# Attention scores from split float32r terms, two heads at a time in the two 64-row halves of the array

**Profile.** The page is one execution under the profiler, slowest core; times in us unless marked ns, Lnnn a source line. Parts: engine busy times, 40 slices in busy tenths (PEclk is TensorE's granted clock), DMA queues, the critical chain, the costliest instruction groups (busy, mean ns, idle before and its releaser), DMA issues.

```text
span 588.8 us, 11089 instructions
## 1 busy us (share of the span) xinstructions
PE 541.2 (92%) x3776; PEld 498.1 (85%) x3776; DVE 364.0 (62%) x872; ACT 382.7 (65%) x1020; POOL 133.0 (23%) x129
## 2 busy tenths in 40 slices
PE   4978998999999989999999889998999888879997
PEld 3966887898889878989898889898989777779996
DVE  5603448756875686668756865678557998752220
ACT  4444687777676767676777666767676876734331
POOL 5512322222222222221322212222212344000000
PEclk9997999999999999999999989999999999979999
DMA  9664511051005200510051005110510300000001
GB/s 229 126 117 134 107 15 14 2 109 26 3 6 104 28 3 3 109 19 9 1 108 22 8 4 108 14 14 1 108 16 14 94 2 1 1 1 28 14 27 40
DMA packets 28194, 26.34 MB, mean 45 GB/s; under 512 B 6605, under 2 KB 26900, under 8 KB 27924
## 3 DMA queue, kind: packets, MB, share of 16 engines
q1 hardware_dynamic: 27994, 25.53, 21.0%
q10 hardware_dynamic: 144, 0.07, 0.1%
HBM read 8.29 MB, written 2.36 MB: 18 GB/s over the span
## 4 chain that ended last, share of the span: by engine, by line
issue 50%; PE 23%; POOL 13%; DVE 9%; DMA 2%; ACT 2%; SPq 1%; POOLq 0%; DVEq 0%; ACTq 0%
POOL P L459 12%; PE bank L920 8%; PE bank L1091 5%; DVE OT L581 4%; PE bank L1031 2%; DVE negmax L767 1%; PE bank L933 1%; DMA K<-in_val_rel 1%; PE bank L898 1%; POOL h_sb L444 1%; PE bank L943 1%; PE bank L1002 1%; PE bank L1011 1%; DVE PT_lo L137 1%; DMA P<-in_pe 1%
## 5 line engine op out<-in xcount | busy, mean ns | idle before, releaser
L459 POOL TENSOR_TENSOR P<-P,rden 128x512 f32<-128x512 f32 x96 | 99.8, 1040 | 343.2 <-DVE rden L772 343.2
L581 DVE TENSOR_TENSOR OT<-bank,OT 64x225 f32<-64x225 f32 (+2 forms) x224 | 102.3, 457 | 54.8 <-PE bank L967 50.6
L933 PE MATMUL bank<-K,Q 96*128 96x256 f32 x384 | 104.7, 396 | 5.8 <-ACT P L615 5.8
L624 ACT ACTIVATE PT_hi<-bank 128x512 fp32r<-128x512 f32 x96 | 57.4, 597 | 75.9 <-PE bank L943 75.6
L615 ACT ACTIVATE P<-bank,negmax 128x256 f32<-128x256 f32 x192 | 88.3, 465 | 9.3 <-DVE negmax L767 8.0
L767 DVE TENSOR_REDUCE negmax<-bank 128x2 f32<-128x512 f32 x96 | 66.2, 689 | 31.4 <-PE bank L933 28.9
L933 PEld LDWEIGHTS bank<-K,Q 96*128 96x128 f32 x384 | 68.3, 195 | 14.5 <-ACT P L615 8.2
L632 ACT ACTIVATE WT<-bank 32x256 fp32r<-32x256 f32 x192 | 72.1, 376 | 11.5 <-PE bank L958 1.7
L943 PE MATMUL bank<-ident,P 128*128 128x128 f32 x384 | 59.9, 279 | 11.4 <-POOL P L459 11.4
L943 PEld LDWEIGHTS bank<-ident,P 128*128 128x128 f32 x384 | 47.3, 143 | 26.3 <-POOL P L459 17.9
L137 DVE TENSOR_TENSOR PT_lo<-bank,PT_hi 128x512 fp32r<-128x512 f32 x96 | 64.8, 675 | 5.7 <-ACT PT_hi L624 5.6
(11 more groups left out here) (93 smaller groups left out, 963.3 us busy)
## 6 DMA issues: line engine op xcount, KB each, us to landing
K<-k_pair SPq DMA_DIRECT2D x16, 384.0 KB, 5.3
Q<-q_pair SPq DMA_DIRECT2D x16, 384.0 KB
Q<-k_pair SPq DMA_DIRECT2D x16, 96.0 KB
out<-OT SPq DMA_DIRECT2D x8, 192.0 KB, 1.9
Q<-k_pair SPq DMA_DIRECT2D x16, 90.0 KB
K<-in_val_rel SPq DMA_DIRECT2D x3, 264.0 KB, 7.8
K<-in_qkw SPq DMA_DIRECT2D x2, 384.0 KB, 6.8
K<-in_qkw SPq DMA_DIRECT2D x4, 192.0 KB, 6.8
```

What stands on the lines that cost most here:

```text
L459: pool.tensor_tensor(P[h % 3][:], P[h % 3][:], rden[:, h % 4, :].unsqueeze(2).to_broadcast([128, TC, S]), ALU.mult).then_inc(probs_scaled, 1)
L581: ins = eng.tensor_tensor(dst, src, dst, ALU.add)
L624: act.activation(PT_hi[h % 2][:], pt_bank[:, :].rearrange("p (k q) -> p k q", k=TC), ACT.Copy).then_inc(pt_hi_ready, 1)
L933: ins = mm(score_bank[h % 2][:, t * S:t * S + S], Q[b.par][:, h, t * 128:t * 128 + 128], K[b.par][0:AUG, h, :], start=True, stop=True)
```

**Starting point.**

| | before |
|---|---|
| device time, median of 3 | 592.53 us (585.52 to 593.25) |
| profiled execution: own time, span | 590.67 us, 588.8 us |
| PE busy | 541.2 us (92%), 3776 instructions |
| PEld busy | 498.1 us (85%) |
| VectorE busy | 364.0 us (62%) |
| ScalarE busy | 382.7 us (65%) |
| GpSimd busy | 133.0 us (23%) |
| DMA | 26.34 MB, 28194 packets |
| mean granted TensorE clock | 0.979 |

**Reference program.**

```python
h = h + attention(layernorm(h))                     # L0_attn_ref, B=8, N=256 tokens, D=192
qkv = (x @ qkv_w.T).reshape(b, n, 3, HEADS, HEAD_DIM).transpose(2, 0, 3, 1, 4)   # 12 heads of 64
q, k, v = (qkv[0], qkv[1], qkv[2])
attn = jnp.einsum('bhqd,bhkd->bhqk', q, k) * scale
r_p_k = tab_kv[iv] + tab_kh[ih]                     # key per pair of tokens: row offset + column offset
attn = attn + jnp.einsum('bhqd,qkd->bhqk', q, r_p_k) * scale
attn = jax.nn.softmax(attn, axis=-1)
out = jnp.einsum('bhqk,bhkd->bhqd', attn, v)
r_p_v = tab_vv[iv] + tab_vh[ih]
out = out + jnp.einsum('bhqk,qkd->bhqd', attn, r_p_v)
out = out.transpose(0, 2, 1, 3).reshape(b, n, QKV_DIM) @ proj_w.T + proj_b
```

**Change tried.** Queries and keys stay in the layout of head pairs (head 2r in partitions 0 to 63, head 2r+1 in 64 to 127) and are split in float32r: ScalarE writes the high part, VectorE the low part. The scores of two heads are computed together at even steps, as four terms (high by high, low by high, high by low, and the relative term), each term as one matmul of 64 contraction rows for the upper half and one for the lower, into two banks. The relative term has its own operand `rel`: 64 rows per head, 32 high and 32 low, against one-hot rows `key_hot_sb`. It is made by 12 DMAs per batch into `rel_whole` and six GpSimd operations. The DMAs of queries and keys are gone. The relative keys take three float32r matmuls in place of one float32 matmul, on tables laid out for a pair (34 and 30 output rows). The tokens 1 to 255 are stored in strips of 5 columns, and the order of the side tiles and of the operations on the other engines changes. `V_hi` carries the one-hot columns twice, so ScalarE writes two thirds of `WT` in one operation. Where the first loads land in memory changes too. The feed-forward block's arithmetic is the same.

```diff
@@ -23,15 +23,20 @@
 ROWS = (S - 1) // SIDE
 MAX_REL = 14
 REL = ROWS + SIDE
-AUG = DH + REL
+OUT = DH + 2 * REL
 NGRP = ROWS + SIDE
 VOCAB = 70
 EPS = 1e-5
 SCALE = DH ** -0.5
 RPT, CPT = 5, 5
+STRIP = CPT
+STRIPS = SIDE // STRIP
 R_TILES = [range(g, min(g + RPT, ROWS)) for g in range(0, ROWS, RPT)]
 C_TILES = [range(g, g + CPT) for g in range(0, SIDE, CPT)]
 RN, CN = PAIRS * SIDE, PAIRS * ROWS
+AW, BW = 2 * ROWS, 2 * SIDE
+A_COLS, B_COLS = (ROWS + 1) * AW, (SIDE + 1) * BW
+THIRDS = PAIRS // 2
 NTOK = S * B
 CHUNK = H * DH
 
...
@@ -46,27 +51,27 @@
     tail = lambda s, *tiles: put(s, *tiles) if with_tail else None
     front = lambda s, *tiles: put(s, *tiles) if with_front else None
     front(0, ("x", 0))
-    tail(0, ("c0", 0))
-    front(1, ("k", 0), ("k", 1))
-    tail(1, ("c0", 1))
-    front(2, ("k", 2), ("q", 0))
+    tail(0, ("c0", 0), ("c0", 1))
+    front(1, ("q", 0), ("q", 1))
+    front(2, ("q", 2))
     tail(2, ("c0", 2))
-    front(3, ("q", 1), ("q", 2))
+    front(2, ("v", 0))
     tail(3, ("r1", 0))
-    front(4, ("a", 0), ("a", 1))
+    front(3, ("a", 0), ("k", 0))
     tail(4, ("r1", 1), ("r1", 2))
-    front(5, ("a", 2), ("a", 3))
-    tail(5, ("r1", 3), ("c1", 0))
-    front(6, ("b", 0), ("b", 1))
-    tail(6, ("c1", 1))
-    tail(7, ("c1", 2))
-    front(7, ("b", 2))
+    front(4, ("a", 1), ("a", 2))
+    tail(5, ("r1", 3))
+    front(5, ("a", 3), ("b", 0), ("b", 1))
+    tail(6, ("c1", 0))
+    front(6, ("b", 2), ("v", 1))
+    tail(7, ("c1", 1), ("c1", 2))
+    front(7, ("k", 1))
     tail(8, ("o", 0))
-    front(8, ("v", 0), ("v", 1))
     tail(9, ("o", 1))
     put(9, ("r0", 0))
     put(10, ("r0", 1), ("r0", 2))
-    front(10, ("v", 2), ("v", 3))
+    front(10, ("v", 2))
+    front(11, ("k", 2), ("v", 3))
     put(11, ("r0", 3))
     return steps
...
+FIRST_FRONT = [[("x", 0)], [("q", 0), ("q", 1)], [("q", 2), ("k", 0)], [("k", 1), ("k", 2)], [("a", 0), ("a", 1)],
+               [("a", 2), ("a", 3)], [("b", 0), ("b", 1)], [("b", 2)], [("v", 0), ("v", 1)], [("v", 2), ("v", 3)]]
...
-FRONT_DMAS = 8
+FRONT_DMAS = 12
...
-ON_DVE = {"x", "v", "r0", "c0", "r1", "c1", "o"}
+ON_DVE = {"x", "q", "k", "v", "r0", "c0", "r1", "c1", "o"}
 
...
+def of_row(t, g):
+
+    return t[:, :, 1:S].rearrange("p r (v a j) -> p v a j r", v=STRIPS, j=STRIP)[:, :, g]
+
+
+def of_column(t, g):
+
+    return t[:, :, 1:S].rearrange("p r (v a j) -> p v j a r", v=STRIPS, j=STRIP)[:, g // STRIP, g % STRIP]
+
+
+def row_sums(G, n):
+
+    return G[:, 0:n * RN].rearrange("p (v q r) -> p v q r", v=STRIPS, r=PAIRS)
+
+
+def column_sums(G):
+
+    return G[:, 0:CPT * CN].rearrange("p (a j r) -> p j a r", j=STRIP, r=PAIRS)
+
+
+def rows_of(t, g):
+
+    return t[:, :, 1:S].rearrange("p r (v a j) -> p r v (a j)", v=STRIPS, j=STRIP)[:, :, :, STRIP * g[0]:STRIP * (g[-1] + 1)]
+
+
+def strip_of(t, j):
+
+    return t[:, :, 1 + j * STRIP * ROWS:1 + (j + 1) * STRIP * ROWS]
...
-        key_rel_sb = sb("key_rel_sb", [128, NGRP + 2, 64])
+        key_hi = sb("key_hi", [128, A_COLS + B_COLS], F32R)
+        key_lo = sb("key_lo", [128, A_COLS + B_COLS], F32R)
+        key_hot_sb = sb("key_hot_sb", [128, S], F32R)
+        in_low = sb("in_low", [128, 1])
...
-        q_pair = sb("q_pair", [128, PAIRS, S])
-        k_pair = sb("k_pair", [128, PAIRS, S])
-        a_stage, b_stage = k_pair[0:64], k_pair[64:128]
-        Q = [sb(f"Q{p}", [AUG, H, S]) for p in range(2)]
-        K = [sb(f"K{p}", [128, H, S]) for p in range(2)]
-        V_hi = [sb(f"V_hi{p}", [128, TC, H, AUG], F32R) for p in range(2)]
...
+        rel_stage = sb("rel_stage", [128, PAIRS, S])
+        a_stage, b_stage = rel_stage[0:AW], rel_stage[64:64 + BW]
+        rel_whole = sb("rel_whole", [128, PAIRS, S])
+        rel = sb("rel", [128, PAIRS, S], F32R)
+        q_hi[0] = sb("q_hi0", [128, PAIRS, S], F32R)
+        q_lo[0] = sb("q_lo0", [128, PAIRS, S], F32R)
+        k_hi = sb("k_hi", [128, PAIRS, S], F32R)
+        k_lo = sb("k_lo", [128, PAIRS, S], F32R)
+        V_hi = [sb(f"V_hi{p}", [128, TC, H, OUT], F32R) for p in range(2)]
...
             def place_front(b):
-                qk_used = known(b.at(H, -H))
-                ready = [known(b.at(n, n)) for n in (TILES["q"], 1, TILES["a"], TILES["b"])]
-                wait(sp, scores_ready, qk_used)
-                for src, dst, staged, n, sent in ((k_pair, K, k_ready, ready[1], k_sent),
...
-                    sp.wait_ge(staged, n)
-                    for e in range(2):
-                        sp.dma_start(dst[b.par][0:DH, e::2, :], src[64 * e:64 * e + 64, :, :]).then_inc(sent, 16)
-                if b.ahead:
-                    load_val_rel()
-                for src, kind, r0, parts, ev in ((a_stage, "a", DH, ((0, SIXTEEN), (SIXTEEN, ROWS)), ready[2]),
-                                                 (b_stage, "b", DH + ROWS, ((0, SIDE),), ready[3])):
-                    sp.wait_ge(moved[kind], ev)
+                wait(sp, rel_ready, b.at(THIRDS))
+                for src, kind, r0, n, parts in ((a_stage, "a", 0, ROWS, ((0, SIXTEEN), (SIXTEEN, ROWS))),
+                                                (b_stage, "b", ROWS, SIDE, ((0, SIDE),))):
+                    sp.wait_ge(moved[kind], b.at(TILES[kind], TILES[kind]))
                     for lo, hi in parts:
-                        for e in range(2):
-                            sp.dma_start(Q[b.par][r0 + lo:r0 + hi, e::2, :],
-                                         src[32 * e + lo:32 * e + hi, :, :]).then_inc(front_dma, 16)
+                        for quadrant in range(4):
+                            e, r = quadrant // 2, REL * quadrant + r0
+                            sp.dma_start(rel_whole[r + lo:r + hi, :, :],
+                                         src[n * e + lo:n * e + hi, :, :]).then_inc(front_dma, 16)
...
             for p in range(2):
                 for t in range(TC):
-                    pool.tensor_copy(V_hi[p][:, t, :, DH:AUG],
-                                     hot_sb[:, t, :].unsqueeze(1).to_broadcast([128, H, REL])).then_inc(hot_placed, 1)
-
+                    pool.tensor_copy(V_hi[p][:, t, :, DH:OUT].rearrange("p h (c f) -> p h c f", c=2),
+                                     hot_sb[:, t, :].unsqueeze(1).unsqueeze(1).to_broadcast([128, H, 2, REL])
+                                     ).then_inc(hot_placed, 1)
+
...
+            def place_rel(b, j):
+
+                if j == 0:
+                    pool.wait_ge(front_dma, b.at(16 * FRONT_DMAS, 16 * FRONT_DMAS))
+                wait(pool, scores_ready, b.at(H, 4 * j + 4 - H))
+                pairs = slice(2 * j, 2 * j + 2)
+                pool.tensor_tensor(rel[:, pairs, :], rel_whole[:, pairs, :],
+                                   in_low[:].unsqueeze(2).to_broadcast([128, 2, S]), ALU.mult).then_inc(rel_hi_ready, 1)
+                pool.wait_ge(rel_hi_ready, b.at(THIRDS, j + 1))
+                high_low(pool, rel[:, pairs, :], rel_whole[:, pairs, :], rel[:, pairs, :]).then_inc(rel_ready, 1)
...
                     scale(b, h)
                     if h == 1 and b.exists(1):
                         add_bias(b.after(1))
+                    if h >= H - THIRDS and b.exists(1):
+                        place_rel(b.after(1), h - (H - THIRDS))
...
-            if j == 0 and kind in ("q", "k"):
+            if j == 0 and kind == "q" and on_act:
+                wait(eng, scores_ready, b.at(H, -H))
+            if kind == "k" and on_act:
+                wait(eng, scores_ready, b.at(H, 4 * j + 4 - H))
+            if j == 0 and kind == "a":
                 wait(eng, front_dma, b.at(16 * FRONT_DMAS))
...
             if kind in ("q", "k"):
-                dst = {"q": q_pair, "k": k_pair}[kind]
-                ins = copy(dst[:, 2 * j:2 * j + 2, :], G[:, :].rearrange("p (r s) -> p r s", r=2),
-                           SCALE if kind == "q" else 1.0)
+                pairs = slice(2 * j, 2 * j + 2)
+                hi, lo = (q_hi[p], q_lo[p]) if kind == "q" else (k_hi, k_lo)
+                whole = G[:, :].rearrange("p (r s) -> p r s", r=2)
+                if on_act:
+                    if kind == "k":
+                        eng.wait_ge(t0_added["k"], b.at(TILES["k"], j + 1))
+                    copy(hi[:, pairs, :], whole, SCALE if kind == "q" else 1.0).then_inc(moved_hi[kind], 1)
+                    return
+                if kind == "k":
+                    first = whole[:, :, 0]
+                    eng.tensor_scalar(first, first, key_t0s[:, 0:1], None, ALU.add).then_inc(t0_added["k"], 1)
+                eng.wait_ge(moved_hi[kind], b.at(TILES[kind], j + 1))
+                if kind == "q":
+                    ins = eng.scalar_tensor_tensor(out=lo[:, pairs, :], in0=whole, scalar=SCALE,
+                                                   in1=hi[:, pairs, :].bitcast(F32), op0=ALU.mult, op1=ALU.subtract)
+                else:
+                    ins = high_low(eng, lo[:, pairs, :], whole, hi[:, pairs, :])
...
```

(166 more changed lines are left out.)

112 lines of the change are left out of this document (49 added, 63 removed).

**Forecast.** The prediction took TensorE to bound the kernel: 592.5 us, less 52 us of saved matmul work, plus 8 us given back for VectorE holding TensorE, made 548 us, with 524 to 577 us as the range.

**After the run.** Run time went up by 8.7%.

The changed kernel takes 642.07 us (median of 4, 638.97 to 644.05), the kernel before in the same comparison 591.35 us: ratio 1.087, 95% interval 1.081 to 1.093. It is slower, where 548 us was forecast. The profiled execution took 644.05 us, its span is 642.2 us.

What follows compares the result with a forecast made beforehand.

Steps and rivals of the forecast that it cites:

- the work on TensorE shrinks by 52 us: Scores and relative keys on TensorE: about 4 us and 2.5 us saved a batch, together 6.5 us, 52 us over eight.
- what leaves TensorE leaves the time, until VectorE comes near its own limit: Steady state: TensorE busy 58.5 and 56.6 of 60 us bounds the kernel, VectorE 42.5 and 39.8 us.
- The 8 us given back: VectorE, busy about 45 us of a 51 us batch: its maxima, reciprocals and evacuations sometimes hold TensorE, adding 8 us.
- The clock was taken as near 1.0: TensorE in 60 us of steady state before the change: granted clock near 1.0.
- The way to a slower kernel that was named: Array halves don't overlap, relative keys save nothing, VectorE delays TensorE: about 617 us; slower by over 2% had chance 0.05.
- a VectorE that delays TensorE: Part of the slower case: loaded VectorE delays TensorE, 5 us beside 0.4 us x 48 pairs.
- its 96 copies: ScalarE: the change removes 96 copies of 376 ns.

**Why the prediction was wrong.**

The main cause of the 51 us: TensorE waits for a chain of operations that goes back and forth between VectorE and ScalarE, and loses half its clock after such waits. The change put exponentials ahead of the copies of the transposed probabilities, on ScalarE, and gave VectorE 48 low parts of queries and keys with waits between it and ScalarE. With the copies first (on ScalarE as before the change, and on VectorE ahead of the maxima too) the kernel took 608 us, with the low parts left out of the computation 587 us, with both 569 us, against 642 us; and the exponentials ahead of the copies on ScalarE, as the only edit to the kernel before, took it from 591 to 654 us.

The sum over the traces says where the time is. Idle is TensorE's span less its busy time; "busy at half clock" is the part of the busy time that lies where the granted clock stood at half, summed over the trace; the work at full clock is the busy time less half of that.

| kernel (profiled run), us | span | idle | busy at half clock | work at full clock |
|---|---|---|---|---|
| before | 588.8 | 47.7 | 19.4 | 531.5 |
| changed | 642.2 | 103.4 | 128.7 | 474.5 |
| changed, copies first | 606.9 | 90.7 | 91.1 | 470.7 |
| changed, no low parts | 584.8 | 74.3 | 52.4 | 484.3 |
| changed, both | 570.6 | 69.8 | 53.8 | 473.9 |
| before, exponentials first | 652.4 | 86.4 | 63.2 | 534.4 |

The last column is an estimate: kernels with the same 4432 matmuls come out between 471 and 484 us.

Point by point:

- That the work on TensorE shrinks by 52 us was right: the table gives 57, and 47 to 61 with its scatter. Sixteen matmuls of two heads take 1.14 us in place of 1.81, two halves in each slot of 0.12 us. The relative keys' matmuls come every 0.061 us (51 of 90 columns) and 0.096 us (45 of 102 columns), 7.4 us a batch in place of 10.7.
- That "what leaves TensorE leaves the time, until VectorE comes near its own limit" is the step that failed. VectorE was busy 60% of the span (62% before), some 43.5 us of a batch of 64.6 us, further from its limit than before, and still held TensorE. The step read busy shares where the latency of a chain decides. In the kernel before, the copies stood first in ScalarE's step and TensorE had no wait for them among its rows; that this rested on the order was not seen, though the diff changes it.
- The 8 us given back for VectorE's chain holding TensorE is the term that was mis-sized. The idle time grew by 55.7 us and the half clock cost another 54.7 us (half of 128.7 less half of 19.4), 110.4 us in all; less 57.0 us of saved work that is the loss of 53.4 us between the two spans. Of the idle time 48.1 us is the wait for the low part of the transposed probabilities alone.
- The clock was taken as near 1.0 and left out of the sum. It fell after stretches with gaps mostly of 1.3 to 2.6 us, the longest 3.6 us: in one place of the changed kernel TensorE was busy for 4.2 us of 8 and then had half clock for 6.8 us. The Trainium skill (TensorE: Matmul & The Clock Gate, Part 1: The HAM clock gate) says that the clock follows how busy the engine has lately been; the trace agrees, with a mean of 0.891 where TensorE was busy 84% of the span against 0.979 at 92%. With the same number and shapes of matmuls it rose to 0.950 when VectorE's work on queries and keys and the waits that go with it were left out, so the half-array matmuls don't hold it down.
- The way to a slower kernel that was named (halves that don't overlap, 617 us) didn't come true; the one that did, a VectorE that delays TensorE, was given one subordinate clause and 5 us.
- GpSimd's six new operations a batch, which make the relative operand, were given no price. They run while VectorE does the layernorm of the next batch, whose two operations of 0.37 to 0.38 us then took up to 1.09 us each; TensorE's wait for it rose from 2.2 to 12.6 us. No run moved them, so what they cost in all is not shown.
- ScalarE did lose its 96 copies (335.5 us busy in place of 382.7), and no gain shows: it was waiting for VectorE, 114 us for the maxima alone (8 us before).

Open: how load and round trips share the 55 us. With round trips and hardly any load the kernel took 622 us, with a somewhat larger load and no round trips 625 us. And why 569 us and not 548 us was left with both edits: its largest waits are for the layernorm and split of the next batch's x, 28 us against 10.5 us in the kernel before. The layernorm's share of that goes with the GpSimd operations beside it; the rearranged side tiles are another candidate. No run touched either.

**What to carry to other kernels.**

When work is taken off the busiest engine, lay out the chain that releases its next piece of work, with every change of engine, and price it anew in the order that the other engines will have; their busy shares don't show it. Copies that free a bank the busy engine waits for go ahead of work that is needed a step later. Splitting a number in high and low parts on two engines costs two or three changes of engine each time, not only the extra operation, and every wait on TensorE may be paid again in clock. Work moved to an idle GpSimd isn't free either: look which VectorE operations with all operands in SBUF it will run beside.

**What the runs showed of the hardware that was not expected.**

- Gaps that are each short (36 of over 1 us, the longest 3.6 us, 72 us in all) went with 140 us of 642 at 1.2 GHz; the kernel before had 12 such gaps, 24 us, and spent 24 us there.
- VectorE's scalar_tensor_tensor on 128x512 float32 with both operands in SBUF took 691 to 693 ns with no GpSimd operation beside it and 1486 to 1523 ns while GpSimd's tensor_tensor operations ran (from 100 us on, in the kernel whose VectorE made operations of the same size on a constant table). With one operand in PSUM, in the changed kernel, it took 691 to 694 ns with and without them. A tensor_scalar on 128x192 with all operands in SBUF took 0.37 to 0.38 us alone and up to 1.09 us beside GpSimd, and TensorE waited for it.
- The same float32r matmul comes every 0.06 us with 90 columns and every 0.10 us with 102. The first reads fifteen tokens, five in a row in each strip, the second seventeen tokens five apart, and their weights have 34 and 30 columns; which of the differences counts was not tried.
